# Dots and sums of a gathered quarter in different slots of the steps

**Profile.** One profiled execution on the slowest core, in us unless ns is written; L12 is line 12 of the kernel. 1 busy time (PEld: TensorE's weight loads), 2 busy tenths in 40 slices (PEclk: granted clock), 3 DMA queues, 4 the chain that ended last, 5 costly groups with the idle time before them and its releaser, 6 DMA issues.

```text
span 1174.8 us, 21297 instructions
## 1 busy us (share of the span) xinstructions
PE 988.9 (84%) x6557; PEld 737.8 (63%) x6557; DVE 918.4 (78%) x4795; ACT 553.9 (47%) x1427; POOL 800.4 (68%) x789
## 2 busy tenths in 40 slices
PE   8896786899966898987698988698987788987999
PEld 6443454777753677764577674467674567774777
DVE  2876989797789698789889689979688979598550
ACT  2013354564254566244657253656344556427570
POOL 1077777777777777777777775778775777775700
PEclk8798977998988799978899988899998799998999
DMA  2033343687753577744477754377764378773764
GB/s 86 3 97 101 99 152 105 199 270 216 235 152 101 158 254 250 240 140 139 128 241 261 233 155 126 102 239 262 229 193 123 101 228 266 232 239 102 250 201 157
DMA packets 98691, 207.48 MB, mean 177 GB/s; under 512 B 19473, under 2 KB 24338, under 8 KB 98578
## 3 DMA queue, kind: packets, MB, share of 16 engines
q0 software_dynamic: 36864, 100.71, 28.9%
q1 hardware_dynamic: 61138, 105.15, 26.9%
q10 hardware_dynamic: 576, 0.26, 0.1%
HBM read 204.87 MB, written 1.18 MB: 175 GB/s over the span
## 4 chain that ended last, share of the span: by engine, by line
PE 60%; DVE 24%; ACT 7%; issue 6%; POOL 3%; DMA 0%; DVEq 0%
PE X L962 16%; PE X L973 15%; PE ACC L928 10%; DVE stage L692 6%; PE A L949 5%; DVE stage L691 4%; PE A L1061 4%; DVE rows L607 3%; POOL rows L406 3%; DVE top_i L636 3%; ACT rows L446 2%; PE B L1037 2%; DVE top L633 2%; PE A L1062 1%; PE X L892 1%
## 5 line engine op out<-in xcount | busy, mean ns | idle before, releaser
L406 POOL DMA_INDIRECT rows<-in_table,idx x768 | 796.6, 1037 | 311.9 <-issue 232.1
L446 ACT ACTIVATE rows<-rows,vals 128x128 f32<-128x128 f32 x768 | 229.6, 393 | 10.6 <-DVE vals L615 10.6
L949 PE MATMUL A<-stage 64*128 64x128 f32 x1536 | 136.7, 336 | 107.0 <-issue 65.5
L962 PE MATMUL X<-q2Td,stage 128*128 128x128 f32 x1536 | 201.9, 293 | 19.6 <-ACT stage L465 19.3
L962 PEld LDWEIGHTS X<-q2Td,stage 128*128 128x128 f32 x1536 | 195.8, 206 | 30.3 <-issue 28.1
L928 PE MATMUL ACC<-rows,ident 128*128 128x512 f32 x384 | 199.8, 661 | 10.4 <-ACT rows L446 10.4
L949 PEld LDWEIGHTS A<-stage 64*128 64x128 f32 x1536 | 120.4, 236 | 125.1 <-issue 79.4
L973 PEld LDWEIGHTS X<-stage,gd 128*128 128x128 f32 x1536 | 174.8, 192 | 5.3 <-issue 5.3
L973 PE MATMUL X<-stage,gd 128*128 128x128 f32 x1536 | 176.8, 275 | 0.0
L465 ACT ACTIVATE stage<-X 128x512 f32<-128x512 f32 x192 | 114.0, 596 | 123.1 <-PE X L962 117.6
L607 DVE CUSTOM_DVE_ANT_0 rows<-rows,qin 128x128 f32<-128x128 f32 x768 | 166.8, 284 | 4.7 <-DMA rows<-in_table,idx 4.7
(11 more groups left out here) (153 smaller groups left out, 902.6 us busy)
## 6 DMA issues: line engine op xcount, KB each, us to landing
stage<-in_down_t SPq DMA_DIRECT2D x192, 256.0 KB, 4.0
stage<-in_up_t SPq DMA_DIRECT2D x192, 256.0 KB, 3.7
rows<-in_table,idx POOLq DMA_INDIRECT x768
h<-in_txt SPq DMA_DIRECT2D x16, 64.0 KB
gd<-in_patches SPq DMA_DIRECT2D x1, 768.0 KB
out<-res SPq DMA_DIRECT2D x10, 64.0 KB
gd<-in_wq_ffn SPq DMA_DIRECT2D x1, 512.0 KB, 6.1
gd<-in_keys SPq DMA_DIRECT2D x1, 512.0 KB, 6.7
```

Of the source, the lines that this page charges most:

```text
L406: nc.gpsimd.indirect_dma_start(rows[:, k, :], None, table, bass.IndirectOffsetOnAxis(ap=idx[:, j, k:k + 1], axis=0)).then_inc(s_rows[c], 16)
L446: ins = nc.scalar.activation(up, up, ACT.Copy, scale=vals[:, k:k + 1])
L949: last = mm(A[:, 2 * (s % 2) + h, n * P:(n + 1) * P], hot_i[r, buf, n, :], hot_w[r, buf, n, :], start=True, stop=True)
L962: last = mm(X[:, s % 2, n * P:(n + 1) * P], w[:, n, :], q2Td[:], start=True, stop=True)
```

**Starting point.**

| | before |
|---|---|
| time, median of 3 runs | 1175.09 us (1174.98 to 1177.57) |
| the profiled execution: its own time | 1176.53 us |
| its span in the profile | 1174.8 us |
| PE (TensorE) busy | 988.9 us, 84% |
| DVE (VectorE) busy | 918.4 us, 78% |
| ACT (ScalarE) busy | 553.9 us, 47% |
| POOL (GpSimd) busy | 800.4 us, 68% |
| chain that ended last, by engine | PE 60%, DVE 24%, ACT 7%, issue 6%, POOL 3% |
| mean granted TensorE clock | 0.901 of full speed |

**Computes.**

```python
s, idx = jax.lax.top_k(sub_scores, K)                    # two halves, 128 keys each
...
best_s, best_pos = jax.lax.top_k(all_scores, K)
indices = jnp.take_along_axis(all_idx, best_pos, axis=-1)
w_down = w_down_embed[indices]
w_up = w_up_embed[indices]
x = jnp.einsum('nd,nhkd->nhk', q_tok, w_down)
x = jax.nn.gelu(x)
vals = x * jax.nn.softmax(best_s, axis=-1)
out = jnp.einsum('nhk,nhkd->nd', vals, w_up)
```

**Patch.** Dots and what follows them on VectorE and ScalarE get one plan (`dotted`), the sums on TensorE another (`summed`, four slots a step). With the eight quarters numbered 0 to 7, dots stand 0, 1, 2 in the dense step, 3, 4 in the first gathered step and 5, 6, 7 in the second; sums stand 7 of the group before and 0 in the dense step, 1 to 4 in the first gathered step, 5, 6 in the second. Quarter 7 is scaled in the dense step (`late`). On ScalarE the squares come ahead of the first gelu of a step; one chunk of one-hots comes a slot sooner; the result of the older tile is formed after the third dots of the dense step. The tail has five quarters instead of six.

```diff
         def gathers(i):
             return GATHERED if i < GROUPS - 1 else 0
-        def quarters(i, j):
-            if j == 0:
-                return [(tile(i - 1, 0), 0, 2), (tile(i - 1, 0), 0, 3), (tile(i - 1, 1), 1, 0)]
-            return [(tile(i - 1, 1), 1, q) for q in (1, 2, 3)]
-        def quarters_dense(i):
-            return [(tile(i - 1, 0), 0, 0), (tile(i - 1, 0), 0, 1), None]
-        LAST = [(tile(GROUPS - 2, 0), 0, q) for q in (2, 3)] + [(tile(GROUPS - 2, 1), 1, q) for q in range(QUARTERS)]
+        def quarter(i, n):
+            return tile(i - 1, n // QUARTERS), n // QUARTERS, n % QUARTERS
+        def dotted(i, j):
+            return [quarter(i, 3), quarter(i, 4), None] if j == 0 else [quarter(i, n) for n in (5, 6, 7)]
+        def dotted_dense(i):
+            return [quarter(i, n) for n in (0, 1, 2)]
+        def summed(i, j):
+            return [quarter(i, n) for n in (1, 2, 3, 4)] if j == 0 else [None, quarter(i, 5), quarter(i, 6), None]
+        def summed_dense(i):
+            return [None, quarter(i - 1, 7) if i > 0 else None, quarter(i, 0), None]
+        LAST = [quarter(GROUPS - 1, n) for n in range(3, 2 * QUARTERS)]
         def stored(t):
...
         WEIGHTS = [[2, 2, 2, 2, 0, 1, 2, 1], [2, 2, 0, 0, 0, 0, 0, 0]]
-        HOTS = [[2, 3, 3, 0, 2, 1, 1, 0], [3, 1, 0, 0, 0, 0, 0, 0]]
+        HOTS = [[2, 3, 3, 0, 2, 2, 0, 0], [3, 1, 0, 0, 0, 0, 0, 0]]
         PRODUCTS = [0, 3, 6, 2, 9, 4, 3, 5]
...
                 nc.scalar.copy(va[:, :, 0:DH], B[:, 0:P].rearrange("p (h j) -> p h j", j=DH)).then_inc(s_v, 1)
-            def step(f, three, patch=None, dense=None, work=nothing, ahead=None):
-                if three[0]:
-                    gelu(three[0][0], three[0][2])
+            def step(f, three, patch=None, dense=None, work=nothing, ahead=None, late=None):
                 act.wait_ge(s_s_p, f + 1)
...
                 ins.then_inc(s_sq, 1)
+                if three[0]:
+                    gelu(three[0][0], three[0][2])
+                if late:
+                    scale_up(late[0], late[2])
                 work(0)
...
                     work(6)
-                if dense is None and three[2]:
+                if dense is not None:
                     scale_up(three[2][0], three[2][2])
-                    work(7)
+                work(7)
                 act.wait_ge(s_dif, f + 1)
                 nc.scalar.activation(ex[:], dif[:], ACT.Exp).then_inc(s_ex, 1)
-                if dense is not None and three[2]:
-                    scale_up(three[2][0], three[2][2])
                 if dense is not None:
...
             def dense_step(i):
                 f = i * GROUP + 2
-                step(f, quarters_dense(i), dense=i, ahead=(f + 1, None, f - 1) if gathers(i) else None)
+                step(f, dotted_dense(i), dense=i, ahead=(f + 1, None, f - 1) if gathers(i) else None,
+                     late=quarter(i - 1, 7) if i > 0 else None)
             def gathered_step(i, j):
...
                 def work(place):
...
                     back(place)
-                step(f, quarters(i, j), work=work, ahead=(f + 1, None, f - 1))
+                step(f, dotted(i, j), work=work, ahead=(f + 1, None, f - 1))
             act.wait_ge(s_fold, 1)
...
             def step(f, par, t, three, patch=None, dense=None, hots=nothing, weighs=nothing, ahead=None,
-                     before=None, at_start=None, at_middle=None):
+                     before=None, at_start=None, at_scores=None, at_middle=None):
                 src = h0[:, par, :]
...
                     dots(*three[2])
+                if at_scores:
+                    at_scores()
                 def between():
...
             def dense_step(i):
                 f = i * GROUP + 2
-                step(f, f % 2, None, quarters_dense(i), dense=i,
+                step(f, f % 2, None, dotted_dense(i), dense=i,
                      ahead=(f + 1, (f + 1) % 2, None) if gathers(i) else None, before=1,
-                     at_start=(lambda: result(tile(i - 1, 1) - GATHERED)) if i > 0 else None)
+                     at_scores=(lambda: result(tile(i - 1, 1) - GATHERED)) if i > 0 else None)
             def gathered_step(i, j):
                 f = i * GROUP + 3 + j
-                step(f, f % 2, tile(i, j), quarters(i, j),
+                step(f, f % 2, tile(i, j), dotted(i, j),
                      before=j - 1 if j else None,
...
                     result_dense(i - 1)
-                if n == 2:
-                    result(t - 1)
                 if n < 2:
                     one_hots(i, range(n * CHUNKS // 2, (n + 1) * CHUNKS // 2))
+                    if n == 1:
+                        result(t - 1)
                 elif n < 4:
...
                 last.then_inc(s_v_p, 1)
-            def step(f, t, three, work, patch=None, dense=None, ahead=None, before_output=None, wgt=None):
+            def step(f, t, four, work, patch=None, dense=None, ahead=None, before_output=None, wgt=None):
                 if patch != 0:
...
                     fold_bias()
+                if four[0]:
+                    sum_up(*four[0])
                 work(0)
...
                 mm(B[:, P:2 * P], onT[:], wout[:], start=True, stop=True).then_inc(s_y_p, 1)
-                if three[0]:
-                    sum_up(*three[0])
+                if four[1]:
+                    sum_up(*four[1])
                 work(2)
...
                        stop=True).then_inc(s_sc_p, 1)
-                if three[1]:
-                    sum_up(*three[1])
+                if four[2]:
+                    sum_up(*four[2])
                 work(4)
...
                 work(7)
-                if three[2]:
-                    sum_up(*three[2])
+                if four[3]:
+                    sum_up(*four[3])
+                if dense == GROUPS - 1:
+                    for n in (1, 2):
+                        sum_up(*quarter(dense, n))
                 if dense is not None:
...
             def dense_step(i):
                 f = i * GROUP + 2
-                step(f, None, quarters_dense(i), spread(sums, i - 1, SUM) if i > 0 else filled(16, 0, 12, 0, 0, 0, 0, 40),
+                step(f, None, summed_dense(i), spread(sums, i - 1, SUM) if i > 0 else filled(16, 0, 12, 0, 0, 0, 0, 40),
                      dense=i, ahead=(f + 1,) if gathers(i) else None)
             def gathered_step(i, j):
...
                 at = i * CHUNKS + start
-                step(f, tile(i, j), quarters(i, j), work, ahead=(f + 1,), wgt=(at, at + sum(counts[:4])),
+                step(f, tile(i, j), summed(i, j), work, ahead=(f + 1,), wgt=(at, at + sum(counts[:4])),
                      before_output=(lambda: pe.wait_ge(s_scal, i + 1)) if j == 0 else None)
...
             project(0, 0)
-            step(0, 0, [None] * 3, filled(0, 0, 12, 0, 0, 0, 0, 0), patch=0, ahead=(1, 1))
-            step(1, 1, [None] * 3, filled(40, 0, 12, 0, 0, 0, 0, 40), patch=1, ahead=(2,))
+            step(0, 0, [None] * 4, filled(0, 0, 12, 0, 0, 0, 0, 0), patch=0, ahead=(1, 1))
+            step(1, 1, [None] * 4, filled(40, 0, 12, 0, 0, 0, 0, 40), patch=1, ahead=(2,))
             for i in range(GROUPS):
...
                 else:
-                    sums(i, range((n - 4) * SLICES // 2, (n - 3) * SLICES // 2))
+                    sums(i, range(SLICES // 2))
                 sum_up(*LAST[n])
+            sums(i, range(SLICES // 2, SLICES))
```

**Estimate beforehand.** VectorE was taken to bound the first gathered step, TensorE the other two. About 11 us a period, less 4 to 5 of stall and 1 for the dense step, left about 5 in five periods: 1150 us, between 1126 and 1172.

**Outcome.** The kernel now needs 1.9% more time.

| | before | after |
|---|---|---|
| time, median of 4 runs each | 1176.33 us (1174.98 to 1177.58) | 1199.45 us (1197.28 to 1201.49) |
| ratio, 95% interval | | 1.0194 (1.0176 to 1.0213) |
| span of the profiled execution | 1174.8 us | 1197.9 us |
| PE / DVE / ACT / POOL busy | 988.9 / 918.4 / 553.9 / 800.4 us | 989.5 / 917.4 / 555.2 / 796.0 us |

What follows compares the result with a forecast made beforehand.

Steps and rivals of the forecast that it cites:

- The gain of about 5 us in each of five periods, 25 us: Whole kernel: about 11 us a period gained, less stall and fuller dense step, net about 5 us in five periods.
- VectorE sets the first gathered step, and 3.5 us of dots leave it: First gathered step, 68.3 us: VectorE works 62.3, TensorE 49.4; one quarter's dots, 3.5 us, move to the dense step.
- TensorE sets the second gathered step, and 3.4 us of sum and 3.9 us of scaling leave it: Second gathered step, 64.1 us, TensorE at 56.9: one quarter's sum, 3.4 us, and scaling, 3.9 us, leave it.
- A stall of 4 to 5 us from the late gathers, and 1 us for the dense step: Per period: late gathers stall VectorE in the first gathered step 4 to 5 us; the fuller dense step costs 1.
- The tail, which the prediction left as it is: End of the kernel: the prediction left the tail as it is, with no gain or loss counted.
- The way to the other side: Every first step: late gathers hold VectorE 10 us or more, second returns 4; near 1190 us; slower given 0.11.

**Why the prediction was wrong.**

**The main cause.** The change made the kernel slower because dots of two quarters moved a slot ahead of gathers that GpSimd could not deliver sooner: 16.5 of the 23 us arose so, at the start. GpSimd issues one gather after the other, 1.03 us each with a gap of 0.31, and the first group finds it without a lead: VectorE waited 8.3, 2.6 and 8.3 us for rows in the first two steps, which took 129.2 us instead of 112.7. With half of the first tile's gathers left out and all dots in their new slots they took 104.7 us (which also spares a wait of 4.7 us that the kernel before had). With the dots alone put back in their old slots, and the tail with them, the kernel took 1166.11 us, 33 less. Giving only the first group its old dots won 8 us, as the waits turned up in the second group, which took 193.1 us instead of 182.2 before.

**The gain of about 5 us in each of five periods, 25 us.** Two steps of this sum failed. A steady period gained nothing: it took 182.6 us instead of 181.4, for the reasons in the next three paragraphs. And the multiplication took the first group for one of five steady periods, which put its waits for rows at nothing. In the first group the gathers start at 59 us and run without a break (the 64th starts at 141.3 us, and at 142.8 us before), so the rows of the third and fifth quarter land when they do, whatever the plan; the prediction never asked when, though it named GpSimd as nearly full.

**VectorE sets the first gathered step, and 3.5 us of dots leave it.** The dots left, and the step took 63.9 us instead of 63.2. A wait of 2.2 us for rows came in. More was lost further on: before, the search began behind the third dots, with all scores ready, and ran 3.3 us without a gap; now it waits 1.3 and three times 0.5 us for TensorE's scores. The search in one first step on VectorE, before and after:

```profile
720.11 3.26 DVE L633 MAX8 top<-A 128x8 f32<-128x128 f32 x16
```

```profile
737.50 0.89 DVE L641 MAX8 top<-A 128x8 f32<-128x128 f32 x4 [1.27 <-PE A L1074]
738.87 0.89 DVE L641 MAX8 top<-A 128x8 f32<-128x128 f32 x4 [0.48 <-PE A L1074]
740.25 0.89 DVE L641 MAX8 top<-A 128x8 f32<-128x128 f32 x4 [0.48 <-PE A L1074]
741.62 0.89 DVE L641 MAX8 top<-A 128x8 f32<-128x128 f32 x4 [0.48 <-PE A L1074]
```

**TensorE sets the second gathered step, and 3.4 us of sum and 3.9 us of scaling leave it.** This was the largest miss within a period, and wrong for the second half of the step. From the search to the next mask VectorE shows no wait after and 0.7 us of waits before, so it is VectorE that sets this half. TensorE came to its end of the step 4.2 us sooner, but from mask to mask the step fell by 1.2 us only, from 67.3 to 66.1. TensorE's wait that the scaling was blamed for shrank from 3.85 to 2.72 us, and ScalarE, behind which TensorE stands, now waits itself for VectorE. TensorE's line in that step before, then one line of ScalarE and one of TensorE after:

```profile
811.33 4.32 PE L962 MATMUL X<-q2Td,stage 128*128 128x128 f32 x24 [3.85 <-ACT stage L465]
```

```profile
828.82 1.20 ACT L473 ACTIVATE stage<-X 128x512 f32<-128x512 f32 x2 [3.42 <-DVE gd L711]
```

```profile
829.56 4.44 PE L972 MATMUL X<-q2Td,stage 128*128 128x128 f32 x24 [2.72 <-ACT stage L473]
```

With sum and scaling put back there the step took 69.3 us, 3.2 more, so part of the forecast gain was real and part hidden under VectorE. The clock may be a second reason, which no run parts from this one: with a sum less in the step TensorE's busy time hardly changed (59.65 and 60.48 us below), and its mean granted clock was 0.90 to 0.92 of full speed, against 0.95 in three of the four periods before. One such step from mask to mask, before and after (length, busy PE, PEld, DVE, ACT, POOL, clock, DMA):

```profile
754.91:821.77 66.86, 59.65 (x419) 48.10 (x416) 56.97 (x263) 42.87 (x103) 52.54 (x48) 0.95 0.71 231
```

```profile
773.11:839.65 66.54, 60.48 (x410) 50.72 (x409) 56.17 (x263) 38.09 (x87) 51.90 (x49) 0.90 0.74 238
```

**A stall of 4 to 5 us from the late gathers, and 1 us for the dense step.** The mechanism was right. The stall measured 2.2 us, the dense step grew by 1.8; in it VectorE now waits 5.8 us, before 1.1, for ScalarE's exponential, which stands behind a scaling:

```profile
680.73 0.22 DVE L675 TENSOR_REDUCE sm<-dif 128x8 f32<-128x64 f32 x1 [1.07 <-ACT dif L531]
```

```profile
700.54 0.22 DVE L683 TENSOR_REDUCE sm<-dif 128x8 f32<-128x64 f32 x1 [5.79 <-ACT dif L540]
```

Stall and dense step trade: with the exponential put ahead of that scaling the dense step fell to 50.7 us, the stall rose to 4.7, and the kernel took 1205.88 us. In the new order the period is one path: dense mask, late sum of the last quarter, two quarters of gathers (44 us), dots, the rest of two steps. The Trainium skill (Perfetto Trace Analysis, What "DMA-bound" means) counts it as one way of being DMA-bound when the track of the issuing engine is solid with DMA issues, a time in which descriptors are made and not data moved. This trace agrees: GpSimd is at 128 gathers of 1.34 us, 171 us of a period of 182, while the gathers' queue takes 28.7% of the DMA engines' span.

**The tail, which the prediction left as it is.** The tail fell by 2.3 us, but the last dense step, put at nothing, grew by 6.5: in it two sums, 3.4 us each, were put ahead of the transposes that the next one-hots need, and VectorE's first one-hot waits 7.6 us for them. Before, with no sum there, it waits 0.7 us; with the new sums alone, which leave one of the two there, 4.1 us. In this order, before, new sums alone, after:

```profile
1047.67 0.29 DVE L691 TENSOR_SCALAR stage<-number,scal 128x128 f32<-128x128 f32 x1 [0.71 <-ACT scal L540]
```

```profile
1039.66 0.29 DVE L699 TENSOR_SCALAR stage<-number,scal 128x128 f32<-128x128 f32 x1 [4.14 <-ACT scal L547]
```

```profile
1073.06 0.29 DVE L699 TENSOR_SCALAR stage<-number,scal 128x128 f32<-128x128 f32 x1 [7.58 <-ACT scal L547]
```

That is 3.4 us of wait for each sum. The two sums are not all of it: with both there, but the last quarter of the group before scaled and summed in its old place, the last dense step took 47.3 us instead of 50.2 (43.7 before).

**The way to the other side** was late gathers, behind the late sum of the last quarter, that hold VectorE 10 us or more in every period. That stall stayed at 2.2 us. What held VectorE for 19 us was the start, where the gathers ran without a break and waited for no sum: so the direction was named, and the reason for most of it was not.

**What to carry to other kernels.**

Before a consumer is moved sooner, look up when its data lands in the first group as well as in a steady period: a producer that is nearly full has no lead to give, and the consumer waits for it. Name the engine of a stretch of a step by who has no wait in it, not by who is busiest. And try the halves of a change apart: here the new sums alone made the kernel 1.0% faster, while the new dots alone, with each sum in the slot of its dots, made it 3.2% slower, in part because one sum then waited 12 us a period for its accumulator.

**What the runs showed of the hardware.**

GpSimd's zero fill of 128x16384 elements took 13.75 us, from 5.82 us on, and a copy on VectorE that ran beside it ended only behind it. Both in the run that halves the first gathers:

```profile
5.82 13.75 POOL L404 MEMSET rows<- 128x16384 f32 x1
```

```profile
8.56 11.15 DVE L863 COPY wqk<-gd 128x256 f32<-128x256 f32 x1 [6.17 <-DMA wout<-in_w_out]
```

VectorE's copy took 11.15 us instead of 0.29 us in the kernel after, and ended 0.14 us behind the fill. The Trainium skill (SBUF — State Buffer, SBUF: two separate sides) says of the port pair that the two engines share that it is locked for a whole instruction and the other one blocks; these two lines agree.
